# Offset maps asked for four tiles ahead, the first two tiles placed by TensorE, column distances on ScalarE, two convolution banks

### What does this kernel compute?

```python
# layer 0: x is (8, 128, 64, 64), 3x3 taps, dilation 2, 2 deformable groups
om   = grouped_conv(gn(x), offset_w, offset_b, DG)            # 54 maps a pixel
off  = om[:, :36].reshape(B, DG, 9, 2, 64, 64)                # row, column offsets
mask = sigmoid(om[:, 36:]).reshape(B, DG, 9, 64, 64) * 2.0
val  = bilinear_gather(gn(x), grid + tap + off) * mask[:, :, None]
x    = x + einsum('bgckhw,ogck->bohw', val, w)                # 128 x 128 x 9
# layer 1
xf   = rfft2(gn(x))                                           # 64 x 64
x    = x + irfft2(contract(xf[:, :, corners], w1, w2))        # 134 MB of weights a core
```

### What does the change do?

- The constants and image 1 are loaded after image 0's last quarter has landed.
- Tiles 0 and 1 of image 0 don't pass through DRAM: TensorE places their rows by a matrix of zeros and ones (`place_first`, from a new input `firstp`), ScalarE adds the bias and writes `ompx`. Sorting and storing the first half comes after.
- Maps are asked for four tiles ahead, not three. VectorE turns them after two of the three products; the convolution is added last.
- Column distances: ScalarE forms |offset + constant| itself, in twelve operations a tile; GpSimd's difference is gone.
- Convolution tiles take turns in two PSUM banks.
- In step 1 the maps of the next half are sorted after one group of samples, not three, and biased earlier; `scale_weights` comes before `distances`.

```diff
+def place_offsets(boff, half):
+    sel, bias = np.zeros((QUARTER, OMP, 2, 3, 2, 32), np.float32), np.zeros((2, 2, 32, 3), np.float32)
+    for row, source in map_order(half):
+        ky, n = row // 18, row % 18
+        g, o = source // OMH ^ half, source % OMH
+        for j in range(2):
+            sel[offset_slot(g, j)[1], o, j, ky, :, n] = 1
+        bias[:, :, n, ky] = boff[source]
+    return np.concatenate([sel.reshape(128, 384), bias.reshape(128, 3)], 1)
...
+        def first_banks(n):
+            a, b = (v_ps[0][0][:], v_ps[1][0][:, 0:256]) if n == 0 else (conv_ps[:], v_ps[0][1][:, 0:256])
+            return a[:, 0:256], a[:, 256:512], b
+        def conv_bank(b, m):
+            return x_ps if m % 2 and not (b == B - 1 and m == 3) else conv_ps
...
@@ sync @@
             load_pixels(0, 1)
-            sp.dma_start(x1[1][:], x[1]).then_inc(s_x[1], 16)
...
+            sp.wait_ge(s_xq[NCH // 2 - 1], 16)
+            sp.dma_start(x1[1][:], x[1]).then_inc(s_x[1], 16)
...
                     for i in range(2):
                         store_maps(sp, b + 2, i)
+                if t == 1 and b > 0:
+                    load_maps(sp, n + 3)
+                if n + 4 < ALL and (t > 0 or b == 0):
+                    load_maps(sp, n + 4)
...
-                if n + 3 < ALL:
-                    load_maps(sp, n + 3)
...
                 if c == 3:
-                    store_maps(sp, 0, 1)
-                    load_maps(sp, 1)
+                    for i in range(2):
+                        store_maps(sp, 0, i)
+                if c == 5:
+                    load_maps(sp, 2)
+            load_maps(sp, 3)
             for i in range(2):
                 store_maps(sp, 1, i)
-            load_maps(sp, 2)
@@ gpsimd @@
-            def column_differences(n):
...
-                for e in range(2):
-                    dst = near[n % 2][:, 720:1296].rearrange("p (k u e r) -> p k u e r", u=UNITS, e=2, r=4)[:, :, :, e]
-                    ins = pool.tensor_tensor(dst, omt[n % 2][:, :, e, 6:12, None].to_broadcast([128, 12, UNITS, 4]),
-                                             base[:, 0:24].rearrange("p (u r) -> p u r", r=4)[:, None].to_broadcast([128, 12, UNITS, 4]), ALU.add)
@@ scalar @@
-                cols = near[n % 2][:, 720:1296]
-                act.wait_ge(s_col, PRIME + n + 1)
-                act.activation(cols, cols, ACT.Abs).then_inc(s_dist, 1)
+                cols = near[n % 2][:, 720:1296].rearrange("p (k g x e r) -> p k g x e r", g=DG, x=3, e=2, r=4)
+                offs = maps_at[:, :, 6:12].rearrange("p k (g x) e -> p k g x e", x=3)
+                for r in range(4):
+                    for e in range(2):
+                        act.activation(cols[:, :, :, 0:3:2, e, r], offs[:, :, :, 0:3:2, e], ACT.Abs, bias=base[:, r:r + 1])
+                    ins = act.activation(cols[:, :, :, 1, :, r], offs[:, :, :, 1], ACT.Abs, bias=base[:, 4 + r:5 + r])
+                ins.then_inc(s_dist, 1)
...
-                    if g == 2:
+                    if g == 0:
...
                 values(b, t, sorted_maps if t == 1 else None)
+                if t == 0:
+                    scale_weights(b)
                 if n + 2 < ALL:
                     distances(n + 2)
                 if t == 0:
-                    scale_weights(b)
                     offsets_copied(b + 2)
...
+            act.dma_start(spare_first, firstp).then_inc(s_maps, 16)
+            act.wait_ge(s_xq[NCH // 2 - 1], 16)
             for dst, src in ((base, c_hat), (wcv[:], wconv)):
                 act.dma_start(dst, src).then_inc(s_const, 16)
...
             offsets_copied(0)
-            maps_biased(0, 0)
-            store_maps(act, 0, 0)
-            maps_biased(0, 1)
-            load_maps(act, 0)
+            for n in range(2):
+                act.wait_ge(s_dir, n + 1)
+                for ky in range(3):
+                    ins = act.activation(ompx[n][:, 256 * ky:256 * ky + 256], first_banks(n)[ky], ACT.Identity, bias=first_bias[:, ky:ky + 1])
+                ins.then_inc(s_mld[n], 64)
+            for i in range(2):
+                maps_biased(0, i)
             distances(0)
@@ vector @@
-                dve.tensor_tensor(part, conv_ps[:], part, ALU.add).then_inc(s_band, 1)
+                dve.tensor_tensor(part, conv_bank(b, m)[:], part, ALU.add).then_inc(s_band, 1)
...
                 if n + 2 < ALL:
                     cut_distances(n + 2)
+                    mask_rows(n + 2)
+                    weights(n + 2, 0)
+                    weights(n + 2, 1)
                 if n + 3 < ALL:
                     turn_maps(n + 3)
                 if n + 2 < ALL:
-                    mask_rows(n + 2)
-                    weights(n + 2, 0)
+                    weights(n + 2, 2)
                 if t >= 1:
                     add_conv(b, t - 1)
-                if n + 2 < ALL:
-                    weights(n + 2, 1)
-                    weights(n + 2, 2)
...
             turn_maps(0)
+            turn_maps(1)
@@ tensor @@
+            def place_first(n):
+                for h in range(2):
+                    for ky in range(3):
+                        y = 8 * n + 4 * h - 2 * ky
+                        for r in range(0, 4, 2):
+                            at = max(y + r, 0)
+                            ins = pe.matmul(first_banks(n)[ky][64 * h:64 * h + 64, W * r:W * (r + 2)], first[:, at // 8, ky, :],
+                                            om_of(0, 0)[:, W * (at % 8):W * (at % 8 + 2)], start=True, stop=True)
+                ins.then_inc(s_dir, 1)
...
-                    pe.wait_ge(s_band, PRIME + NCH * b + m)
+                    pe.wait_ge(s_band, PRIME + NCH * b + max(m - (1 if conv_bank(b, m) != conv_bank(b, m - 1) else 0), 0))
...
-                sample(b, t, range(3))
                 if t == 1:
+                    sample(b, t, range(1))
                     sort_maps(b + 2)
+                    sample(b, t, range(1, GROUPS))
+                else:
+                    sample(b, t, range(3))
...
             for k in range(TAPS):
                 maps_tap(1, k)
+                if k == 0:
+                    pe.wait_ge(s_raw, PRIME + 2)
+                    for n in range(2):
+                        place_first(n)
                 if k == 1:
-                    sort_maps(0)
                     group_variance(1)
                     spread_mean(1)
+                if k == 4:
+                    pe.wait_ge(s_mld[1], PRIME + 64)
+                    sort_maps(0)
             keep_clock_up(1)
             sort_maps(1)
-            keep_clock_up(3)
+            keep_clock_up(5)
```

More of the change, by code:

```diff
@@ L48 @@
 OMP = 32
-NEAR, NBASE = 5, 30
+NEAR, NBASE = 5, 14
 MROW = (H + 8) * W
@@ L65, in constants_l0 @@
 def constants_l0():
-    p, u, r = np.arange(128)[:, None, None], np.arange(UNITS)[None, :, None], np.arange(4)[None, None, :]
+    p = np.arange(128)[:, None]
     base = np.zeros((128, NBASE), np.float32)
-    base[:, 0:24] = ((p % 32 + 2 * (u % 3)) % 4 + 2 - 4 * (p // 32 % 2) - r).reshape(128, 24)
-    base[:, 24:29] = 2 - np.arange(NEAR)
+    for odd in range(2):
+        base[:, 4 * odd:4 * odd + 4] = (p % 32 + 2 * odd) % 4 + 2 - 4 * (p // 32 % 2) - np.arange(4)
+    base[:, 8:13] = 2 - np.arange(NEAR)
     n = np.arange(128) % 64
-    base[:, 29] = 2 * REACH * ((n < OMC) & (n % 18 < 2 * UNITS))
+    base[:, 13] = 2 * REACH * ((n < OMC) & (n % 18 < 2 * UNITS))
     same = (np.arange(C)[:, None] // 4 == np.arange(C) // 4)
@@ L120, in select_offsets, with build_l0 @@
     return sel.reshape(128, 2, 128)
-def build_l0(nc, x, xq, wofp, bofp, wconv, wspec, c_hat, c_select, c_group, c_ident, c_fw, c_fh, c_ih, c_iw, tables, xnt, maps, kept, x1, xpad, outer, hat, pixels, early, s_w, s_kept, fint, stats1, shared, sem, B):
+def place_offsets(boff, half):
[7 more added lines that the diff above has]
+    return np.concatenate([sel.reshape(128, 384), bias.reshape(128, 3)], 1)
+def build_l0(nc, x, xq, wofp, bofp, wconv, wspec, c_hat, c_select, firstp, c_group, c_ident, c_fw, c_fh, c_ih, c_iw, tables, xnt, maps, kept, x1, xpad, outer, hat, pixels, early, s_w, s_kept, fint, stats1, shared, sem, B):
     with ExitStack() as ctx:
@@ L148, in build_l0 @@
         base = hat[:, 4416:4416 + NBASE]
-        spare_val = val[1][:].rearrange("p k r c -> p (k r c)")
+        first, spare_val = (val[i][:].rearrange("p k r c -> p (k r c)") for i in range(2))
+        spare_first = first[:, 0:387]
+        first, first_bias = first[:, 0:384].rearrange("p (j k n) -> p j k n", j=2, k=3), first[:, 384:387]
         xn = [pixels[:, 1024 + 512 * i:1536 + 512 * i] for i in range(2)]
@@ L169, in build_l0 @@
         s_mst, s_mld = [[sem(f"maps{i}_stored{q}") for i in range(2)] for q in range(2)], [sem(f"maps_loaded{i}") for i in range(2)]
-        s_mt, s_col, s_dist, s_hat = sem("maps_turned"), sem("column_differences"), sem("distances_ready"), sem("hat_step")
```

(60 more changed lines are left out.)

### What did one profiled run look like?

The page is one execution under the profiler, slowest core; times in us unless marked ns, Lnnn a source line. Parts: engine busy times, 40 slices in busy tenths (PEclk is TensorE's granted clock), DMA queues, the critical chain, the costliest instruction groups (busy, mean ns, idle before and its releaser), DMA issues.

```text
span 790.5 us, 15466 instructions; the slowest of 8 cores (774.8 to 790.5 us)
## 1 busy us (share of the span) xinstructions
PE 603.1 (76%) x6415; PEld 362.2 (46%) x6415; DVE 328.1 (42%) x418; ACT 274.6 (35%) x797; POOL 95.7 (12%) x71
## 2 busy tenths in 40 slices
PE   2745695998999768699989999765766566575985
PEld 1212373665656445466679455322322233232552
DVE  4507676777787466567533222111111111111233
ACT  0205563344436423334334344323122232222331
POOL 6204222223312011111000000000000000000001
PEclk9976776887888967787878899979797898978899
DMA  8753442565462636233696799999999999999996
GB/s 247 199 146 114 111 106 60 128 200 153 93 143 67 182 90 197 69 81 80 225 335 209 252 339 340 344 346 330 343 346 336 334 342 352 343 325 337 342 341 232
DMA packets 42529, 181.03 MB, mean 229 GB/s; under 512 B 5160, under 2 KB 18904, under 8 KB 23256
## 3 DMA queue, kind: packets, MB, share of 16 engines
q1 hardware_dynamic: 40490, 178.24, 71.1%
q10 hardware_dynamic: 1966, 1.76, 0.7%
HBM read 168.97 MB, written 11.01 MB: 228 GB/s over the span
## 4 chain that ended last, share of the span: by engine, by line
DMA 47%; PE 35%; issue 5%; SPq 5%; DVE 4%; POOL 2%; ACT 1%; DVEq 0%; ACTq 0%; POOLq 0%
DMA x<-wspec 13%; DMA ompx<-map_scratch 10%; DMA hat<-wspec 8%; PE v_ps L757 8%; PE l_ps L1584 6%; PE conv_ps L807 4%; DMA xpad<-wspec 4%; DMA outer<-wspec 4%; DMA weights<-wspec 4%; PE conv_ps L810 3%; DMA map_scratch<-pixels 2%; SPq L253 2%; SPq L282 2%; PE l_ps L1675 2%; PE l_ps L1596 2%
## 5 line engine op out<-in xcount | busy, mean ns | idle before, releaser
L1525 DVE COPY ys<-l_ps 128x256 f32<-128x256 f32 x128 | 54.4, 425 | 273.0 <-PE l_ps L1584 273.0
L437 ACT ACTIVATE val<-v_ps 128x432 f32<-128x432 f32 (+1 forms) x204 | 85.7, 509 | 160.5 <-PE v_ps L757 160.5
L1399 ACT ACTIVATE yt<-l_ps 64x32 f32<-64x32 f32 x256 | 49.1, 192 | 219.9 <-PE l_ps L1596 216.7
L757 PE MATMUL v_ps<-samp,patch 64*64 64x144 f32 (+2 forms) x2312 | 98.4, 333 | 12.2 <-DVE samp L633 11.1
L757 PEld LDWEIGHTS v_ps<-samp,patch 64*64 64x64 f32 x2312 | 89.7, 165 | 36.3 <-issue 18.1
L633 DVE STREAM_TRANSPOSE samp<-outer 128x1536 f32<-128x1536 f32 x52 | 88.6, 1750 | 31.2 <-PE v_ps L757 31.2
L807 PE MATMUL conv_ps<-val,wcs 128*128 128x512 f32 x96 | 60.4, 753 | 35.7 <-DVE x L642 35.7
L810 PE MATMUL conv_ps<-val,wcs 128*128 128x384 f32 (+1 forms) x192 | 78.3, 494 | 0.0
L395 POOL TENSOR_TENSOR hat<-hat 128x288 f32<-128x288 f32 x36 | 48.8, 1373 | 242.9 <-DVE hat L598 242.9
L622 DVE TENSOR_TENSOR outer<-hat 128x960 f32<-128x960 f32 x52 | 74.6, 1467 | 0.5
L1596 PE MATMUL l_ps<-table_ident,ys 128*128 128x128 f32 x256 | 60.9, 323 | 0.2 <-DVE ys L1525 0.2
(11 more groups left out here) (175 smaller groups left out, 676.4 us busy)
## 6 DMA issues: line engine op xcount, KB each, us to landing
weights<-wspec SPq DMA_DIRECT2D x36, 1024.0 KB, 32.4
front<-wspec SPq DMA_DIRECT2D x21, 1024.0 KB, 33.2
x<-wspec SPq DMA_DIRECT2D x20, 1024.0 KB, 33.0
patch<-xn_scratch SPq DMA_DIRECT2D x72, 256.0 KB, 4.8
xpad<-wspec SPq DMA_DIRECT2D x14, 1024.0 KB, 33.2
pixels<-wspec SPq DMA_DIRECT2D x13, 1024.0 KB, 32.1
hat<-wspec SPq DMA_DIRECT2D x12, 1024.0 KB, 32.5
outer<-wspec SPq DMA_DIRECT2D x12, 1024.0 KB, 32.8
```

The lines of the kernel that those rows point to most:

```text
L437: act.activation(val[t % 2][:, k0:, rows:rows + 4, at:at + n], v_ps[h][g % 3][:, 0:432].rearrange("p (k r c) -> p k r c", r=4, c=12)[:, k0 ...
L757: ins = pe.matmul(out[:, k0 // 12:, x0:x1, at:at + 4], patch[t % 2][64 * h:64 * h + 64, j, CG * d:CG * (d + 1)], src[:, k0 // 12:, x0:x1, ...
L1399: act.activation(dst, src, ACT.Identity).then_inc(s_ce, 1)
L1525: dve.tensor_copy(ys[n % 3][:].rearrange("p q o -> p (q o)"), m_ps[n % 3][:, 0:256]).then_inc(s_y, 1)
```

### What were the times without the change?

| | before |
|---|---|
| median of 3 runs | 792.02 us (791.74 to 797.54) |
| profiled execution, slowest core | 792.28 us, span 790.5 us |
| spans of the 8 cores | 774.8 to 790.5 us |
| granted TensorE clock, the 8 cores | 0.823 to 0.866 |
| DMA | 181.03 MB, mean 229 GB/s |

### What did the forecast say?

The prediction took the first layer to be bound by a chain of waits through the maps' DRAM trip, with TensorE's 15.2 us under each step. It summed 24 + 10 + 16 + 8 - 7 = 51 us saved: 741 us, 720 to 764.

### Faster or slower?

Faster: a run takes 9.5% less time than it did.

| | before | changed |
|---|---|---|
| median | 791.88 us (788.86 to 797.54) | 717.83 us (717.16 to 732.04) |
| ratio, 95% interval | | 0.9051 (0.8965 to 0.9138) |
| profiled execution, its span | 792.28 us, 790.5 us | 717.16 us, 715.4 us |
| granted TensorE clock, the 8 cores | 0.823 to 0.866 | 0.875 to 0.908 |

A forecast was written before the change was run, and what follows sets the result against it.

The forecast's parts named there:

- What the first layer saves, the end gets nearly whole.: First layer, about 400 us of the span: the weight stream behind starts late only because its buffers hold that layer.
- Start: sampling goes from 98.4 to 72 us, 24 us saved.: Start of the first layer: tile 0 placed from PSUM needs no DRAM, so sampling begins near 72 us; 24 us saved.
- A step takes 15.2 us, which is TensorE's work.: Steps of both images: 15.2 us where nothing stalls; an earlier load brings both near it, saving 10 + 16 us.
- The second bank: Stall before 283.19 us: named with the turn moved behind two products as reason for a saving of some 8 us.
- ScalarE's twelve operations and VectorE in series cost 7 us.: Every step: ScalarE gets 3 to 4 us more, in series with VectorE; a step taken at 15.7 us, costing 7 us.
- Image 1: from 17.9 to 15.7 us a step.: Image 1's six steps: 17.9 us each come near 15.2, saving 16 us, before the series cost puts a step at 15.7.
- The stall ahead of step 2 of image 1 shrinks by 8 us.: Stall before 283.19 us, where the second half of image 1's maps makes its trip: shrinks by some 8 us.
- image 0's steps: Image 0's six steps: 16.9 us each come near 15.2 with the earlier load, saving 10 us before the series cost.

The follow-up runs named there:

- the new start and the old steps: Changed kernel with loads three ahead, maps turned first, addition behind the first product, one bank; new start and ScalarE's distances stay: 773.6 us; with two banks 732.5 us.

### Why was the prediction wrong?

The kernel went from 791.9 to 717.8 us; the prediction was 741, with 720 to 764. The direction was right, 51 us were forecast and 74 came. The main cause is the second convolution bank. With it taken out of the changed kernel the time is 752.8 us, 35 more; put into the kernel before alone it gives 762.1, 28.5 less; put between the new start and the old steps it takes 773.6 to 732.5. It does two things: TensorE's first tap no longer waits for VectorE's addition (35.7 us of idle time became 2.8), and TensorE is granted a higher clock. Second is the new start, which with ScalarE's distances and the old steps takes 773.6 us against 792. With two banks VectorE's order adds 8 us and the fourth tile of lead 6; with one bank the two together are worth 21 (773.6 to 752.8). The distances on ScalarE bring nothing: with GpSimd's difference put back the executions took 706.4 to 729.2 us, and step 8 of image 1 began some 5 us earlier at a like clock.

Step by step, as I had put it:

- **What the first layer saves, the end gets nearly whole.** Right: step 8 of image 1 began 69.5 us earlier and the end came 75.1 us earlier. The further 5.6 us come from comparing two different cores: over all eight the rest took 389 to 400 us before and 393 to 396 after.
- **Start: sampling goes from 98.4 to 72 us, 24 us saved.** Misread. The sampling at 98.4 us on the chain was that of step 1; step 0 had begun at 75.8 and begins at 64.0 now. Seen at step 2 the start saves 30.8 us. With the first tiles through DRAM again step 2 began 21 us later on the slowest core, and 13 to 18 on the six cores that kept the full clock.
- **A step takes 15.2 us, which is TensorE's work.** This is the step that failed. The 15.2 us were its work at a granted clock of 0.81. At 1.00 the same work takes 12.9 us, and six steps of image 0 took 76.8 us where the forecast had about 94. I had put 15.2 under every step as a floor, and the clock row of the page, which said 6 to 8 there, was in front of me. Before any sum, the floor of a step has to be asked for at both clocks.
- **The second bank** was given no term of its own, only a share in the 8 us ahead of step 2 of image 1. It was the largest part. The page had it: the dearest idle time of TensorE in the first layer, 35.7 us, stood at the first tap and was released by the addition. I followed the chain to the load, which is where VectorE waited, and credited the cure to the earlier load; the earlier load is worth 6 us.
- **ScalarE's twelve operations and VectorE in series cost 7 us.** The mechanism was right and the size near. The operations take 4.0 us a tile (44.6 and 28.2 us for 18 tiles), 3.3 more than the one operation before them, as estimated. In image 0 of the changed kernel they cost nothing, TensorE being busy 94.4 of 96 us. Behind it they do: VectorE waits 19.7 us for them, against 5.4 with GpSimd's difference put back, and step 8 of image 1 comes some 5 us later for it.
- **Image 1: from 17.9 to 15.7 us a step.** Too good: 16.8. TensorE waits 4.3 us in step 4 for the largest offset, which VectorE forms at the end of step 3. In step 5 tile 4 waits 1.3 us for the addition of tile 3, whose bank it shares. In step 6 tile 5 waits 1.5 us; the trace puts that down to the addition as well, but the tap begins at 290.79 us, when VectorE has just read the largest offset out of the second bank (290.43 to 290.70), and the program makes it wait for that. The clock was 0.78 in these steps. The chain of the changed kernel in step 4:

```profile
252.31 0.17 DVE fcol L699
...
252.52 0.37 PE x_ps L874
252.89 4.46 PE v_ps L780 x72
```

- **The stall ahead of step 2 of image 1 shrinks by 8 us.** Right: 6.9. The bank alone is enough for it: in the kernel before with two banks that stretch takes 41.6 to 44.2 us, for 52.3 to 53.7 with one.

In terms of the sum, the cost of ScalarE's operations divided between the images: image 0's steps brought 24.7 us for the 6 or 7 forecast, the start 30.8 for 24, the end 5.6 for none, image 1's steps 7.1 for about 12.

What stays open is why the clock follows the bank. In the kernels with one bank TensorE ran at 0.77 to 0.85 over the six steps of image 0, with two banks at 0.89 to 1.00. Idle time in these steps goes with it only in part. The changed kernel has none, and 1.00; with loads three tiles ahead it has 3 to 6 us, and 0.96 to 0.98; with one bank 13 to 19, and 0.79 to 0.85. But the kernel before idles about as long in them with one bank (9 us, 0.77 to 0.80) as with two (8 to 13 us, 0.89 to 0.94), and with the first tiles through DRAM two cores had 0.81 without any idle time and six had 1.00, with the same program. The idle time in the start changed nothing. So the runs show that the second bank raises the clock in all three kernels that it was put into or taken out of, and not by what.

### What carries over to other kernels?

When one engine waits for another in every step, look at the group row of the waiting instruction before following the chain further back: what released it may be an addition that only happens to stand behind a load, and a second buffer at that instruction can be worth more than a faster load. Give TensorE's work a price at each clock that the trace grants, and let the fast one set the floor of a step. An order that puts the freeing of a buffer last needs the second buffer to be worth its full price: without it TensorE's first taps waited 22.4 us for VectorE, with it 2.8.

### What did the runs show of the hardware?

- The granted clock of TensorE had a level of 0.81 that holds for whole steps, between 1.2 GHz (0.50, seen after idle time) and 2.4 GHz (1.00). A step without idle time takes 12.94 us at 1.00 and 15.07 us at 0.81. The Trainium skill, TensorE: Matmul & The Clock Gate, in the part on the clock gate, tells of a third state at 13/16 (81.2%) that a limiter puts on a whole die when three of its cores run dense multiplications. The level agrees with the 0.81 measured. Its scope doesn't always: in one execution cores 0 and 1 had 0.81 and cores 2 and 3 of the same die 1.00, from 97 to 257 us, and in the changed kernel all eight cores had 1.00 from 80 to 180 us with TensorE busy nearly throughout; at 196 us the four cores of one die then went to 0.81 together.
- In these traces the 0.81 begins on two neighbouring cores within 1 us of each other. With one bank it began at 182 us on cores 0 and 1, at 126 on 2 and 3, at 162 on 4 and 5, and at 129 on 6 and 7.
- VectorE's product of 128x960 took 1467 ns in the mean before the change and 1211 after. In the old order, in which GpSimd's differences run at the same time as the products, it took 1448 and 1467 ns with them and 1254 and 1272 without. In the new order it hardly mattered: 1224 ns with them, 1211 without.
- A ScalarE operation on 128x48 elements took 389 ns, one on 128x144 with its results five places apart 585, and one on 128x144 with its results side by side 396. A third of the elements did not make it three times shorter: by the first two, some 290 of the 389 ns are a fixed cost (an estimate).
